# A tile table in another order of experts: by size, large and small in turn

## The chip, the cores and the metric

The kernel runs on one core of a Trainium2 chip. The metric is the device time of one execution in microseconds (us); the lower, the better. Times of the kernel before: a median of 4026.41 us over three runs, from 4015.87 to 4036.41.

## What is computed

A modulated projection, then a feed-forward layer with a mixture of experts, and the input added at the end. There are 8192 tokens of 512 values, 64 experts with a hidden width of 256, and eight experts for each token:

```python
y = clip(einsum('blc,oc->blo', x * styles, weight) * dcoefs + bias, -256, 256)
shared = (silu(y @ sh_gate_w) * (y @ sh_up_w)) @ sh_down_w
topk_idx, w = _route(y, router_w, e_bias)          # 8 of 64 experts for a token
fe = topk_idx.reshape(-1)
order = argsort(fe, stable=True)
tok = order // K
g = ragged_dot(y[tok], gate_w, group_sizes)        # one group of rows for each expert
u = ragged_dot(y[tok], up_w, group_sizes)
o = ragged_dot(silu(g) * u, down_w, group_sizes) * w.reshape(-1)[order][:, None]
routed = zeros_like(y).at[tok].add(o)
out = x + shared + routed
```

The order in which the groups are worked through does not matter to the sum. The scores have a bias for each expert that spreads widely, so the groups differ much in size, and many experts get no token at all.

## The kernel before

There are two stages, each a block of its own with one instruction stream for each engine and semaphores between them. The second begins when every engine has finished the first.

**First stage.** Sixteen blocks of 512 tokens. For each block TensorE makes y, the router's logits and the shared expert, in eight chunks `c` of 128 hidden columns: gate, up, and the down product of the chunk before. ScalarE takes SiLU and rounds to the high part, VectorE makes the hidden values (`hidden`, L688) and the low part (L30), because each operand is split in two. VectorE also finds each token's experts (`routing`), and POOL scatters each token's number and weight into a list in DRAM, one region of slots for each expert (L406). In the loop these scatters are paced by TensorE's chunks; in the last block they are not. `base - base0` counts the tokens of each expert, on all partitions alike.

In the last block VectorE also writes the **tile table** (`make_table`, L817 to L881), one row for each tile of 128 slots, tile `j` on a partition: 0 where the tile's slots begin, 1 the how-manieth used expert it belongs to (`order`), 2 its number, 3 whether it is the expert's first tile, 4 the number of tiles that must be done before the expert's place in the ring of weights is free, 5 the last group of four tiles, 6 whether the scatter must wait for all earlier ones. The rows come out of comparisons of each expert's running end (`end`) with `j`. So the experts follow one another by number. SyncE then adds the block's output store and the table's store, and the block ends.

**Second stage.** A loop over the table's tiles, four (`UN`) at a time. For each tile SyncE loads 128 slots of the list twice (`list_g`, later `list_s`, L981). POOL gathers the tokens' rows of y (L1036). TensorE turns them (L1090), multiplies by the expert's gate and up weights (12 matmuls, L1099), turns the hidden values (L1108) and multiplies by the down weights (6 matmuls, L1117). ScalarE weighs the result, and POOL adds the rows to the output in DRAM (L1052). The padding slots of a tile point to rows behind the output.

An expert's weights, 1.5 MB, are loaded once, ahead of its first tile, by three transfers on SyncE's queue between the lists (`weights`, L985 to L1000). Before them SyncE waits until the expert two before has been split and the one before has landed:

```python
sp.wait_ge(split, 3 * order + SPLIT_0 - 3)
...
sp.wait_ge(raw_gu_ld, 32 * order)
sp.wait_ge(raw_d_ld, 16 * order)
```

ScalarE casts them to the high part (L1186, `w_gu_h` and `w_dn_h`) and VectorE makes the low part (L30, `w_gu_l` and `w_dn_l`), both in the steps of the one or two tiles ahead of the expert's first, between those tiles' own work. TensorE's first gate/up matmul of an expert waits for all three parts. The first tile's scatter of an expert waits until all earlier adds have landed, since two experts can add to the same row.

Of the kernel before, what the change touches and what calls it, by code (L numbers as in the profile page):

```python
# [32 lines left out]
def build(nc, x, cond, cw, cbias, aff_w, aff_b, router_w, e_bias, gate_w, up_w, down_w,  # L33
# [33 lines left out]
    def sem(name):  # L67
        return top.enter_context(nc.semaphore(name))

    with top:  # L70
# [221 lines left out]
        with ExitStack() as tmp:  # L292
# [40 lines left out]
            dve_ent = sem("dve_ent")  # L333
            scattered = [sem("scattered0"), sem("scattered1")]
            tab_ok, tab_st, table_chain = sem("tab_ok"), sem("tab_st"), sem("table_chain")
            pool_split = sem("pool_split")
            steps = sem("route_steps")
            blk = tmp.enter_context(nc.Block())

            def rows(ap, q, t=None):  # L340

# [82 lines left out]
            def _(pe):  # L424
# [63 lines left out]
                def ranks(i, prep):  # L488
# [38 lines left out]
                def body(i, prep, v):  # L527
                    for c in range(NCH):
# [126 lines left out]
            def _(dve):  # L655
# [130 lines left out]

                def body(i, g, prep, v):
                    pieces = routing(i, g, v)
                    for c in range(NCH):
                        hidden(i, c)  # L790
                        if prep and c == 0:
                            take_cur(i + 1)
                        if prep and c in (0, 1):
                            x_low(i + 1, 2 * c, 1 - v)
                            x_low(i + 1, 2 * c + 1, 1 - v)
                        if prep and c == 5:
                            y_low(i + 1, 1 - v)
                        for _ in range((pieces_of if prep else pieces_of_last).get(c, 0)):
                            next(pieces, None)
                        if prep and c in (3, 4):  # L800
                            y_clip(i + 1, 2 * (c - 3))
                            y_clip(i + 1, 2 * (c - 3) + 1)
                        if not prep and c == 5:
                            make_table()
                    if prep:
                        logits(i + 1)
                    result(i)

                def make_table():

                    at = [0]

                    def small(shape, dt=F32):
                        n = int(np.prod(shape))
                        v = xin[:].rearrange("p t c -> p (t c)")[:, at[0]:at[0] + n]
                        at[0] += n
                        if dt is not F32:  # L817
                            v = v.bitcast(dt)
                        return v if len(shape) == 1 else v.rearrange("p (a b) -> p a b", b=shape[-1])


                    cnt, cnt_i = small([E]), small([E], I32)
                    tiles, used, one_e, end = (small([E + 1]) for _ in range(4))
                    nth = small([E + 1])
                    past, prod = small([TQ, E + 1]), small([TQ, E + 1])
                    jf, eid, start, order, tmp_q = (small([TQ]) for _ in range(5))
                    n_link = [0]
# [11 lines left out]

                    dve.wait_ge(dve_rank, NBLK)  # L840

                    nc.vector.memset(one_e, 1.0)
                    nc.vector.memset(tiles[:, E:E + 1], float(TQ * P))
                    nc.vector.memset(used[:, E:E + 1], 1.0)
                    link(nc.vector.tensor_tensor(cnt, base[:], base0[:], ALU.subtract))
# [12 lines left out]
                    link(nc.vector.tensor_tensor(prod, past, over_tiles(used), ALU.mult))  # L858
# [20 lines left out]
                    link(nc.vector.tensor_scalar(tab[:, :, 5], end[:, E - 1:E].to_broadcast([P, TQ]), -1.0, None, ALU.add))  # L879
# [476 lines left out]
```

## Time and profile before

| | us |
|---|---|
| median of three runs | 4026.41 |
| lowest and highest | 4015.87, 4036.41 |
| the profiled execution's own time | 4045.33 |
| its span, first to last instruction | 4043.6 |

The profile is of one execution, and its own time stands 18.9 us above the median. TensorE is busy for 96% of the span by the records; matmuls are pipelined and their ends are modelled, so short waits between them can be hidden in that number. The first stage's last additions begin at 1417.77 us of the span, and the second stage's first gate/up matmul at 1446.14.

### The profile page before, as it was taken

Reading aid. Unit: us, or ns where it says so; the run is one execution under the profiler, and the core shown is the slowest. Engines: PE = TensorE matmul, PEld = TensorE weight load, DVE = VectorE, ACT = ScalarE, POOL = GpSimd, SP = SyncE. Lnnn points to the kernel's source line nnn. Section 1 sums busy time; section 2 is a strip of 40 time slices with the busy share of each in tenths; the row PEclk is TensorE's granted clock in tenths of the full one; section 3 lists DMA queues with packets and bytes.
Section 4 is the critical chain, followed back from the end, with each engine's and each line's share of the span. In section 5 each row is a group of like instructions: output and inputs, shape, how many; then the busy total and the mean of one; then the engine's idle time right before and its main releaser. Section 6 shows DMA issues by size and latency. Waiting matters only on the chain.

```text
span 4043.6 us, 90661 instructions
## 1 busy us (share of the span) xinstructions
PE 3891.3 (96%) x19158; PEld 3190.3 (79%) x19159; DVE 1649.8 (41%) x3503; ACT 1444.2 (36%) x2807; POOL 1916.6 (47%) x1598
## 2 busy tenths in 40 slices
PE   7999999999999879999999999998899999999997
PEld 6888788888888658888888877886688888888886
DVE  4555555555555433333332333334433333333332
ACT  3222222222222123433433444445434343444333
POOL 1333333333333535555555555554455555555554
PEclk9999999999999889999999999999999999999998
DMA  5112211122111056666766666777776666676665
GB/s 175 42 48 58 64 43 43 48 58 63 42 42 50 24 107 114 124 116 112 138 115 114 126 133 125 125 128 194 168 119 123 116 125 114 126 127 125 114 113 104
DMA packets 372970, 408.94 MB, mean 101 GB/s; under 512 B 192457, under 2 KB 227409, under 8 KB 372881
## 3 DMA queue, kind: packets, MB, share of 16 engines
q0 software_dynamic: 135872, 280.60, 38.6%
q1 hardware_dynamic: 237010, 127.35, 12.4%
q8 instruction: 34, 0.56, 0.1%
q14 instruction: 54, 0.44, 0.1%
HBM read 228.83 MB, written 178.93 MB: 101 GB/s over the span
## 4 chain that ended last, share of the span: by engine, by line
PE 41%; DMA 9%; SPq 6%; issue 6%; DVE 0%; ACT 0%; POOLq 0%; DVEq 0%; ACTq 0%; POOL 0%
PE bank L1099 24%; PE bank L1117 12%; DMA out_dram<-o_rows,list_s 6%; SPq L946 4%; PE bank L1090 3%; PE bank L1108 2%; DMA list_g<-slot_list 2%; SPq L981 2%; DMA raw_d<-in_L_ffn_down_w_dram 1%; DMA raw_gu<-in_L_ffn_up_w_dram 1%; SPq L998 0%; DVE w_dn_l L30 0%; POOLq L946 0%; DMA list_s<-slot_list 0%; SPq L1000 0%
## 5 line engine op out<-in xcount | busy, mean ns | idle before, releaser
L1052 POOL DMA_INDIRECT out_dram<-o_rows,list_s x532 | 862.0, 1620 | 668.4 <-issue 352.5
L1258 DVE TENSOR_TENSOR e_hf<-bank,e_sg 128x256 f32<-128x256 f32 x532 | 225.8, 424 | 1669.0 <-ACT e_sg L1167 965.5
L406 POOL DMA_INDIRECT slot_list<-ent,pos x512 | 498.6, 974 | 860.6 <-PE bank L430 708.1
L1099 PE MATMUL bank<-w_gu_h,x_h 128*128 x2128 | 842.2, 396 | 33.9 <-DVE w_dn_l L30 31.3
L1099 PE MATMUL bank<-w_gu_h,x_l 128*128 x2128 | 837.5, 394 | 0.0
L1099 PE MATMUL bank<-w_gu_l,x_h 128*128 x2128 | 832.9, 391 | 0.0
L1036 POOL DMA_INDIRECT x_rows<-y_rows,list_g x536 | 536.9, 1002 | 563.0 <-issue 345.9
L1167 ACT ACTIVATE e_sg<-bank 128x256 f32<-128x256 f32 x532 | 204.6, 385 | 985.5 <-PE bank L1099 687.3
L1181 ACT ACTIVATE o_rows<-bank,list_s 128x512 f32<-128x512 f32 x532 | 367.0, 690 | 444.8 <-PE bank L1117 390.4
L1099 PEld LDWEIGHTS bank<-w_gu_h,x_h 128*128 128x128 f32 x2128 | 402.1, 189 | 130.8 <-issue 47.6
L1117 PE MATMUL bank<-w_dn_h,e_h_h 128*128 x1064 | 472.1, 444 | 4.8 <-DVE e_h_l L30 2.5
L1099 PEld LDWEIGHTS bank<-w_gu_h,x_l 128*128 128x128 f32 x2128 | 402.3, 189 | 91.1
L1099 PEld LDWEIGHTS bank<-w_gu_l,x_h 128*128 128x128 f32 x2128 | 402.4, 189 | 87.4
L1117 PE MATMUL bank<-w_dn_h,e_h_l 128*128 x1064 | 422.4, 397 | 0.0
L1117 PE MATMUL bank<-w_dn_l,e_h_h 128*128 x1064 | 419.8, 395 | 0.0
L30 DVE TENSOR_TENSOR x_l<-bank,x_h 128x512 fp32r<-128x512 f32 x534 | 369.1, 691 | 31.0 <-ACT x_h L1161 3.1
L1090 PEld LDWEIGHTS bank<-ident_r,x_rows 128*128 128x128 f32 x2136 | 240.0, 140 | 109.2 <-issue 25.7
L1161 ACT CAST x_h<-bank 128x512 fp32r<-128x512 f32 x534 | 313.5, 587 | 6.0 <-PE bank L1090 5.8
L1090 PE MATMUL bank<-ident_r,x_rows 128*128 128x128 f32 x2136 | 246.4, 239 | 35.8 <-DMA x_rows<-y_rows,list_g 35.6
L1117 PEld LDWEIGHTS bank<-w_dn_h,e_h_l 128*128 128x128 f32 x1064 | 200.8, 189 | 52.5
L616 ACT CAST h_h<-stage_d 128x512 fp32r<-128x512 f32 x128 | 79.4, 620 | 425.1 <-DVE stage_d L688 362.9
L1117 PEld LDWEIGHTS bank<-w_dn_h,e_h_h 128*128 128x128 f32 x1064 | 201.5, 189 | 33.9 <-issue 7.4
(203 smaller groups left out, 5711.2 us busy)
## 6 DMA issues: line engine op xcount, KB each, us to landing
xin<-in_x_dram SPq DMA_DIRECT2D x16, 1024.0 KB
y_rows<-yrow SPq DMA_DIRECT2D x64, 256.0 KB
stage_d<-in_x_dram SPq DMA_DIRECT2D x16, 1024.0 KB
out_dram<-stage_d SPq DMA_DIRECT2D x16, 1024.0 KB
raw_gu<-in_L_ffn_gate_w_dram SPq DMA_DIRECT2D x29, 512.0 KB
raw_gu<-in_L_ffn_up_w_dram SPq DMA_DIRECT2D x29, 512.0 KB
raw_d<-in_L_ffn_down_w_dram SPq DMA_DIRECT2D x29, 512.0 KB
list_g<-slot_list SPq DMA_DIRECT2D x536, 1.0 KB
```

What stands on the lines that cost most here:

```text
L30: return nc.vector.tensor_tensor(out, full, high.bitcast(F32), ALU.subtract)
L406: nc.gpsimd.indirect_dma_start(slots, bass.IndirectOffsetOnAxis(ap=pos[v][:, t, k:k + 1], axis=0), ent[v][:, t, k, :], None).then_inc(scat ...
L946: return eng.value_load(trow[0:1, bass.ds(j * FLD + f, 1)], min_val=0 if f != 5 else 4, max_val=top_val)
L1036: nc.gpsimd.indirect_dma_start(xg[u][:], None, y_rows, bass.IndirectOffsetOnAxis(ap=lg[u][:, 0:1].bitcast(U32), axis=0)).then_inc(x_ld[u], 16)
L1052: nc.gpsimd.indirect_dma_start(out, bass.IndirectOffsetOnAxis(ap=ls[u][:, 0:1].bitcast(U32), axis=0), og[u][:], None, compute_op=ALU.add). ...
L1090: last = nc.tensor.transpose(b_x[u % 2][:, k * P:(k + 1) * P].bitcast(F32R), xg[u][:, k * P:(k + 1) * P].bitcast(F32R), ident_r[:])
L1099: last = nc.tensor.matmul(b_gu[u % 2][:], xp[a][:, u % 2, k, :], wgu[b][:, bass.ds(place, 1), k, :].rearrange("p a n -> p (a n)"), start=( ...
L1117: last = nc.tensor.matmul(b_o[u % 2][:], hp[a][:, u % 2, k, :], wdn[b][:, bass.ds(place, 1), k, :].rearrange("p a n -> p (a n)"), start=(k ...
L1161: nc.scalar.copy(xp[0][:, u % 2, :, :].rearrange("p k t -> p (k t)"), b_x[u % 2][:]).then_inc(act_x, 1)
L1167: nc.scalar.activation(sg[:, u % 2, :], b_gu[u % 2][:, 0:H], ACT.Silu).then_inc(act_gu, 1)
L1181: nc.scalar.activation(og[u][:], b_o[u % 2][:], ACT.Copy, scale=ls[u][:, 1:2].bitcast(F32)).then_inc(act_do, 1)
L1258: nc.vector.tensor_tensor(hf[:, u % 2, :], b_gu[u % 2][:, H:2 * H], sg[:, u % 2, :], ALU.mult).then_inc(dve_gu, 1)
```

## The change

The tile table's order of experts is no longer their number. VectorE ranks the used experts by their count of tiles, ties by number, and gives rank `r` (0 the largest) the position `2r`, or `2n - 1 - 2r` where `2r` is not below the count `n` of used experts: the largest first, then the smallest, then the second largest, the second smallest, and so on. The rank is a sum over experts of a comparison, which a matmul takes across partitions: row `e` of `larger` says which experts come after expert `e`, and a matmul with ones adds the rows. A second matmul adds up the tiles of all experts that stand no later than each one, which gives the ends. The table's rows are then made as before, with a beginning and an end for each expert where the running end had been enough. The second stage is the same code.

`make_table` becomes a generator of three parts, which run behind chunks 5, 6 and 7 of the last block instead of all behind chunk 5.

```diff
+                def size_ranks():
+                    pe.wait_ge(dve_larger, 1)
+                    nc.tensor.matmul(misc[0][:, 0:E], ones[0:E, :], larger[0:E, :], start=True, stop=True).then_inc(pe_size_rank, 1)
+
+                def ends():
+                    pe.wait_ge(dve_before, 1)
+                    nc.tensor.matmul(misc[1][:, 0:E], tiles_wide[0:E, :], not_before[0:E, :], start=True,
+                                     stop=True).then_inc(pe_ends, 1)
...
+                        if not prep and c == NCH - 2:
+                            size_ranks()
+                        if not prep and c == NCH - 1:
+                            ends()
                     down(i, NCH - 1)
...
-                        if not prep and c == 5:
-                            make_table()
+                        if not prep and c >= 5:
+                            next(table_parts, None)
...
-                    link(nc.vector.tensor_tensor_scan(end, one_e, tiles, 0.0, ALU.mult, ALU.add))
-                    nc.vector.tensor_tensor_scan(nth, one_e, used, 0.0, ALU.mult, ALU.add)
-                    link(nc.vector.tensor_copy(jf, j_i[:]))
-
-                    link(nc.vector.tensor_tensor(past, over_tiles(end), over_experts(jf), ALU.is_le))
-                    nc.vector.tensor_reduce(eid, past, AX_X, ALU.add)
+
+                    nc.vector.tensor_reduce(n_used, used[:, 0:E], AX_X, ALU.add)
+                    nc.vector.tensor_reduce(total, tiles[:, 0:E], AX_X, ALU.add)
+                    link(nc.vector.scalar_tensor_tensor(out=key, in0=tiles[:, 0:E], scalar=-float(E), in1=iota_e[:],
+                                                        op0=ALU.mult, op1=ALU.add))
+                    link(nc.vector.tensor_tensor(prod_e, key, ident[:, 0:E], ALU.mult))
+                    link(nc.vector.tensor_reduce(key_col, prod_e, AX_X, ALU.add))
...
+                    link(nc.vector.tensor_scalar(tiles_wide, ones[:], tiles_col, None, ALU.mult))
+                    nc.vector.tensor_scalar(larger, key, key_col, None, ALU.is_gt).then_inc(dve_larger, 1)
+                    yield
+
+                    dve.wait_ge(pe_size_rank, 1)
+                    link(nc.vector.tensor_scalar(pos_e, misc[0][:, 0:E], 2.0, None, ALU.mult))
+                    nc.vector.tensor_scalar(prod_e, pos_e, n_used, None, ALU.is_ge)
+                    link(nc.vector.tensor_scalar(swap, pos_e, -2.0, -1.0, ALU.mult, ALU.add))
+                    link(nc.vector.tensor_scalar(swap, swap, n_used, n_used, ALU.add, ALU.add))
+                    link(nc.vector.tensor_tensor(swap, swap, prod_e, ALU.mult))
+                    link(nc.vector.tensor_tensor(pos_e, pos_e, swap, ALU.add))
...
+                    nc.vector.tensor_scalar(not_before, pos_e, pos_col, None, ALU.is_ge).then_inc(dve_before, 1)
+                    nc.vector.tensor_scalar(nth[:, 0:E], pos_e, 1.0, None, ALU.add)
...
+                    yield
+
+                    dve.wait_ge(pe_ends, 1)
+                    link(nc.vector.tensor_copy(end[:, 0:E], misc[1][:, 0:E]))
+                    link(nc.vector.tensor_tensor(begin, end, tiles, ALU.subtract))
+                    nc.vector.tensor_tensor(past, over_tiles(end), over_experts(jf), ALU.is_le)
+                    link(nc.vector.tensor_tensor(prod, over_tiles(begin), over_experts(jf), ALU.is_le))
+                    link(nc.vector.tensor_tensor(prod, prod, past, ALU.subtract))
+                    link(nc.vector.tensor_tensor(prod, prod, over_tiles(ids), ALU.mult))
+                    link(nc.vector.tensor_reduce(eid, prod, AX_X, ALU.add))
                     link(nc.vector.tensor_tensor(prod, past, over_tiles(tiles), ALU.mult))
```

VectorE at the end of the last block. Each row is a line of the file, the operation, the tile written and those read; `xin` holds all of the table's small tiles, `stage_d` the hidden values and later the output. Before, the table's last rows, then chunks 6 and 7, then the final additions (L696):

```order
L879 TENSOR_SCALAR tab<-xin 128x5
L880 TENSOR_SCALAR tab<-tab 128x5 [waits table_chain]
L688 TENSOR_TENSOR stage_d<-bank,sg 128x512 [waits pe_u,act_sg]
L30 TENSOR_TENSOR h_l<-stage_d,h_h 128x512 [waits act_hh]
L688 TENSOR_TENSOR stage_d<-bank,sg 128x512 [waits pe_u,act_sg]
L30 TENSOR_TENSOR h_l<-stage_d,h_h 128x512 [waits act_hh]
L696 TENSOR_TENSOR stage_d<-bank,stage_d 128x512 [waits pe_d,xres_ld]
```

Now, from the second piece's last rows on (L716 is the old L688, L724 the old L696):

```order
L896 TENSOR_SCALAR xin<-xin 128x1
L897 TENSOR_SCALAR xin<-xin 128x1
L716 TENSOR_TENSOR stage_d<-bank,sg 128x512 [waits pe_u,act_sg]
L30 TENSOR_TENSOR h_l<-stage_d,h_h 128x512 [waits act_hh]
L901 COPY xin<-bank 128x64 [waits pe_ends]
L902 TENSOR_TENSOR xin<-xin 128x65 [waits table_chain]
L903 TENSOR_TENSOR xin<-xin 128x325 [waits table_chain]
...
L931 TENSOR_SCALAR tab<-xin 128x5
L932 TENSOR_SCALAR tab<-tab 128x5 [waits table_chain]
L724 TENSOR_TENSOR stage_d<-bank,stage_d 128x512 [waits pe_d,xres_ld]
```

The 26 instructions from L901 to L932 have come to stand between chunk 7's low part and the final additions.

TensorE at chunk 7 of the last block (L445 is the old L430), now:

```order
L445 MATMUL bank<-sh_down_h,h_l 128x512
L518 MATMUL bank<-xin,ones 128x64 [waits dve_larger]
L445 MATMUL bank<-cols_h,sh_gate_h 128x512 [waits act_sg]
...
L445 MATMUL bank<-cols_h,sh_up_h 128x512 [waits dve_h]
...
L522 MATMUL bank<-xin 128x64 [waits dve_before]
L445 MATMUL bank<-sh_down_h,h_h 128x512 [waits dve_hl]
```

The two rows L518 and L522 are new; all else on TensorE, and everything on ScalarE, POOL and SyncE, stands in the order of before.

## Rows read from the trace of the kernel before

**Rows 1.** The page: its first line and TensorE's busy time.

```profile
span 4043.6 us, 90661 instructions
...
PE 3891.3 (96%) x19158; PEld 3190.3 (79%) x19159; DVE 1649.8 (41%) x3503; ACT 1444.2 (36%) x2807; POOL 1916.6 (47%) x1598
```

**Rows 2.** The waits: engine, line, releaser; us in total, times, longest.

```profile
ACT w_gu_h L1186 <- DMA raw_gu<-in_L_ffn_up_w_dram: 114.4, 29, 23.5
...
PE bank L1099 <- DVE w_dn_l L30: 31.3, 24, 2.1
```

**Rows 3.** The chain in order of time: start us, us, what.

```profile
1684.39 2.75 PE bank L1099 x12
...
1904.66 2.75 PE bank L1099 x12
```

**Rows 4.** Stretches, L1099 alone: length, busy (matmuls), granted clock, DMA share, GB/s.

```profile
1446.00:4000.00 2554.00, 1552.89 (x6348) 0.99 0.69 126
1679.30:1965.80 286.50, 177.46 (x732) 1.00 0.69 122
1965.80:1972.20 6.40, 3.02 (x12) 1.00 0.48 86
1972.20:2405.40 433.20, 267.68 (x1104) 1.00 0.69 120
2405.40:2429.20 23.80, 11.72 (x48) 0.93 0.72 153
2429.20:2463.30 34.10, 20.49 (x84) 1.00 0.69 142
2463.30:2615.70 152.40, 93.23 (x384) 1.00 0.70 123
2615.70:2780.40 164.70, 100.60 (x408) 0.99 0.72 136
2780.40:2929.70 149.30, 71.01 (x252) 0.91 0.76 190
2929.70:4000.00 1070.30, 660.54 (x2724) 1.00 0.68 121
```

**Rows 5.** The same view of the first six tiles of the dense stretch.

```profile
2780.40:2829.10 48.70, 22.53 (x72) 0.89 0.83 227
```

**Rows 6.** Timeline of SyncE's queue, 1950 to 1960: start us, us, what.

```profile
1950.96 0.40 SPq L998 DMA_DIRECT2D raw_gu<-in_L_ffn_gate_w_dram  x1
...
1954.89 0.58 SPq L981 DMA_DIRECT2D list_g<-slot_list  x1
...
1959.67 0.40 SPq L998 DMA_DIRECT2D raw_gu<-in_L_ffn_gate_w_dram  x1
```

**Rows 7.** Timeline of ScalarE, 1958 to 1965 (in brackets: idle before, releaser).

```profile
1958.52 1.48 ACT L1186 CAST w_gu_h<-raw_gu  x1 [1.58 <-DMA raw_gu<-in_L_ffn_up_w_dram]
...
1964.99 1.48 ACT L1186 CAST w_gu_h<-raw_gu  x1 [1.90 <-DMA raw_gu<-in_L_ffn_up_w_dram]
```

**Rows 8.** Timeline of VectorE at the table and the last block's end.

```profile
1376.64 0.11 DVE L842 MEMSET xin<- 128x65 f32 x1
...
1379.42 0.49 DVE L856 TENSOR_TENSOR xin<-xin 128x325 f32<-128x325 f32 x1
...
1384.90 0.21 DVE L880 TENSOR_SCALAR tab<-tab 128x5 int32<-128x5 int32 x1
...
1417.77 2.48 DVE L696 TENSOR_TENSOR stage_d<-bank,stage_d 128x512 f32<-128x512 f32 x4 [3.79 <-PE bank L430]
```

**Rows 9.** Timeline of TensorE at the last block's chunk 7.

```profile
1387.43 0.50 PE L430 MATMUL bank<-cols_h,sh_up_h 128*128 128x512 f32 x1 [3.54 <-issue]
```

**Rows 10.** A stretch behind it, all of TensorE; columns as in rows 4.

```profile
1390.00:1411.00 21.00, 6.05 (x12) 0.58 0.02 1
```

**Rows 11.** Timelines: POOL's last scatter, SyncE's first load of the next stage.

```profile
1405.67 0.96 POOL L406 DMA_INDIRECT slot_list<-ent,pos  x1 [0.30 <-issue]
...
1426.83 0.25 SPq L976 DMA_DIRECT2D trow<-tile_table  x1
```

More of the change, by code:

```diff
@@ L335, in build @@
             tab_ok, tab_st, table_chain = sem("tab_ok"), sem("tab_st"), sem("table_chain")
+            dve_larger, pe_size_rank, dve_before, pe_ends = (sem("dve_larger"), sem("pe_size_rank"), sem("dve_before"),
+                                                             sem("pe_ends"))
             pool_split = sem("pool_split")
@@ L338, in build, with small @@
             blk = tmp.enter_context(nc.Block())
+            at = [0]
+            def small(shape, dt=F32):
+                n = int(np.prod(shape)) * (2 if dt is BF16 else 4) // 4
+                v = xin[:].rearrange("p t c -> p (t c)")[:, at[0]:at[0] + n]
+                at[0] += n
+                if dt is not F32:
+                    v = v.bitcast(dt)
+                return v if len(shape) == 1 else v.rearrange("p (a b) -> p a b", b=shape[-1])
+            larger, not_before = small([E], BF16), small([E], BF16)
+            tiles_wide = small([P], BF16)
             def rows(ap, q, t=None):
@@ L788, in body @@
                     pieces = routing(i, g, v)
+                    table_parts = make_table()
                     for c in range(NCH):
@@ L809, in make_table @@
                 def make_table():
[L811 to L819, printed above, removed]
                     cnt, cnt_i = small([E]), small([E], I32)
-                    tiles, used, one_e, end = (small([E + 1]) for _ in range(4))
+                    tiles, used, end, begin, ids = (small([E + 1]) for _ in range(5))
                     nth = small([E + 1])
+                    key, prod_e, pos_e, swap = (small([E]) for _ in range(4))
+                    total, n_used, key_col, pos_col, tiles_col = (small([1]) for _ in range(5))
                     past, prod = small([TQ, E + 1]), small([TQ, E + 1])
@@ L840, in make_table @@
                     dve.wait_ge(dve_rank, NBLK)
-                    nc.vector.memset(one_e, 1.0)
                     nc.vector.memset(tiles[:, E:E + 1], float(TQ * P))
                     nc.vector.memset(used[:, E:E + 1], 1.0)
+                    nc.vector.memset(ids[:, E:E + 1], float(E))
+                    nc.vector.tensor_copy(ids[:, 0:E], iota_e[:])
+                    nc.vector.tensor_copy(jf, j_i[:])
                     link(nc.vector.tensor_tensor(cnt, base[:], base0[:], ALU.subtract))
@@ new lines, in make_table @@
+                    nc.vector.tensor_reduce(total, tiles[:, 0:E], AX_X, ALU.add)
[3 more added lines that the diff above has]
+                    link(nc.vector.tensor_reduce(key_col, prod_e, AX_X, ALU.add))
+                    link(nc.vector.tensor_tensor(prod_e, tiles[:, 0:E], ident[:, 0:E], ALU.mult))
@@ new lines, in make_table @@
+                    link(nc.vector.tensor_reduce(tiles_col, prod_e, AX_X, ALU.add))
+                    link(nc.vector.tensor_scalar(tiles_wide, ones[:], tiles_col, None, ALU.mult))
[4 more added lines that the diff above has]
+                    nc.vector.tensor_scalar(prod_e, pos_e, n_used, None, ALU.is_ge)
@@ new lines, in make_table @@
+                    link(nc.vector.tensor_scalar(swap, pos_e, -2.0, -1.0, ALU.mult, ALU.add))
+                    link(nc.vector.tensor_scalar(swap, swap, n_used, n_used, ALU.add, ALU.add))
+                    link(nc.vector.tensor_tensor(swap, swap, prod_e, ALU.mult))
+                    link(nc.vector.tensor_tensor(pos_e, pos_e, swap, ALU.add))
+                    link(nc.vector.tensor_tensor(prod_e, pos_e, ident[:, 0:E], ALU.mult))
+                    link(nc.vector.tensor_reduce(pos_col, prod_e, AX_X, ALU.add))
@@ new lines, in make_table @@
+                    nc.vector.tensor_scalar(not_before, pos_e, pos_col, None, ALU.is_ge).then_inc(dve_before, 1)
+                    nc.vector.tensor_scalar(nth[:, 0:E], pos_e, 1.0, None, ALU.add)
+                    nc.vector.tensor_scalar(nth[:, E:E + 1], n_used, 1.0, None, ALU.add)
+                    nc.vector.tensor_scalar(end[:, E:E + 1], total, float(TQ * P), None, ALU.add)
+                    yield
+                    dve.wait_ge(pe_ends, 1)
+                    link(nc.vector.tensor_copy(end[:, 0:E], misc[1][:, 0:E]))
@@ L877, in make_table @@
                     nc.vector.tensor_copy(tab[:, :, 4], start)
-                    link(nc.vector.tensor_scalar(tab[:, :, 5], end[:, E - 1:E].to_broadcast([P, TQ]), -1.0, None, ALU.add))
+                    link(nc.vector.tensor_scalar(tab[:, :, 5], total.to_broadcast([P, TQ]), -1.0, None, ALU.add))
                     nc.vector.tensor_scalar(tab[:, :, 5], tab[:, :, 5], UN.bit_length() - 1, None,
```

## The prediction

> **What bounds the kernel now.** I read the page for its span, then the waits, the chain, a table of stretches, and last the timelines of one expert change and of the hand-over between the stages. The profiled execution spans 4043.6 us, and TensorE is the bound nearly all of it [rows 1]. In the second stage one tile of 128 rows repeats evenly: from the chain's piece at 1684.39 to the one at 1904.66 there are 47 tiles, so 220.27 / 47 = 4.687 us for a tile [rows 3]. Whatever a stretch takes beyond 4.687 us times its tiles (a tile is 12 gate/up matmuls, so the table's count divided by 12) is a loss. The whole loop up to the padding tiles is 529 tiles in 2554.0 us, 2479.4 us of them at the even pace: 74.6 us are lost [rows 4].
>
> The table says where. A stretch there begins with an expert's first tile, so it also holds the wait for the next expert's weights. Ten stretches of long experts (one of 61, the 61 and 31 together, 32, and the six from 2929.7 on) lose 0.6, 2.0, 2.4 and 6.4 us: 11.4 us, or 1.14 us a change. The 21 tiles between 2780.4 and 2929.7, which belong to twelve experts, lose 149.3 - 98.4 = 50.9 us, at a granted clock of 0.91 against 1.00 on either side [rows 4]. Its first six tiles, six one-tile experts, lose 48.7 - 28.1 = 20.6 us, 3.4 us each [rows 5]. The waits name the cause: ScalarE stands before its weight casts until the gate/up weights land, and TensorE stands behind VectorE's last weight split [rows 2].
>
> **The order.** The reference's routing of these inputs uses 28 of 64 experts; tiles of each, in order of number: 50 61 1 61 31 4 7 32 14 20 1 1 1 1 1 1 2 1 1 2 6 3 37 37 38 22 29 64, with three padding tiles behind. The change makes it 64 1 61 1 61 1 50 1 38 1 37 1 37 1 32 1 31 1 29 2 22 2 20 3 14 4 7 6. No tile and no weight load is added or removed, so only the losses at the changes move.
>
> **What a change costs in the new order.** One stretch of before is the new pattern already: a one-tile expert between two of 61 tiles. SyncE issues its load at 1950.96 and the next expert's at 1959.67, 8.7 us later, because the second waits for the first to land, although SyncE stood behind its next list at 1954.89 [rows 6]. ScalarE's casts start 7.6 and 5.3 us after those issues [rows 7]. TensorE's next tile starts at 1972.2, 7.2 us after the second cast, and the one-tile stretch loses 6.4 - 4.7 = 1.7 us [rows 4]. Waits behind it: the list issues queued on SyncE, and so the gathers of later tiles; the 61 tiles after it share a stretch that loses 1.0 us a change, so nothing lasting is handed on.
>
> The sum by rows 4, each kind at the row it is nearest to:
> - The first expert: the rows after it lose 75.7 us in sum, so the first 50 tiles come out 74.6 - 75.7 = -1.1; I keep that. Ten more long experts (61 down to 22 tiles) at 1.14: 11.4 us.
> - Nine one-tile experts at 1.7: 15.3 us. Bounds: 1.1 (a long change) and 3.4 [rows 5].
> - Eight of 20 to 2 tiles. Two of 2 tiles at 1.7; 3 and 4 tiles at the 5.1 us that the 4-tile expert loses (23.8 - 18.7); 7 and 6 at 1.3 (34.1 - 32.8); 14 and 20 at 2.65 (164.7 - 159.4 for both). That is 3.4 + 10.2 + 2.6 + 5.3 = 21.5 us. Bounds: 1.1 and 5.1 each.
>
> Together 47.1 us against 74.6: **27.5 us less**.
>
> The Trainium skill (DMA: Bandwidth & Descriptors, Specifications) puts the fabric ceiling of the sixteen engines at 435 GB/s, by which 1.5 MiB of weights would take an estimated 3.6 us. The rows show 8.7 us between the issues, beside gathers and adds. By the page's figure the second load of a pair would not be held up, the nine losses of 1.7 would go, and the time would be about 3985; I go by the rows.
>
> **What the table costs.** VectorE's table goes from 32 instructions to 57, in three pieces, behind the hidden values of chunks 5, 6 and 7 of the last block. By rows 8 the first 13 of before take 1379.42 - 1376.64 = 2.78 us, 0.21 each, and those from the L856 product to the end 5.7 us. So piece one (19) is 4.1 us, piece two (12) 2.6 us, and piece three is the old 5.7 plus two small and five 325-column instructions at 0.2 and 0.5, 8.6 us. In sum 15.3 us for 8.5. What lies where:
> - The old table, 8.5 us ahead of chunk 6's hidden values, made TensorE stand 3.54 us before chunk 7's up matmuls [rows 9]. With 4.1 us there that goes.
> - The third piece now stands ahead of the final additions. Before, these began at 1417.77, after VectorE had stood 3.8 us behind its last split [rows 8]; now 8.6 us after: 4.8 us later, 1.3 net of the 3.54.
> - Two matmuls of 64 columns on TensorE wait for VectorE. Even at a 512-column row's 0.39 us they are 0.8 us, and piece one is ready when TensorE finishes chunk 5's down products. Queued behind the first is chunk 7's gate.
>
> The cover would be POOL's unpaced scatters, the last of which ends at 1406.6 [rows 11]; the block can't end before them. But from the additions to the next stage's first load it is 1426.83 - 1417.77 = 9.1 us [rows 8, 11], and without the slow stretch described next the additions would start near 1400. That chain ends behind POOL's, so nothing hides the 1.3 us: I take +1.3. Upper bound: +4.8, if TensorE's 3.54 was on no path.
>
> Lower bound: between 1390 and 1411 TensorE got only 12 matmuls done in 21.0 us [rows 10], 18 us more than 12 at 0.23 us each; ScalarE was held too. It ended about 4 us after the last scatter [rows 11]. If the new order lets TensorE get through chunk 7's up matmuls before it, up to 18 us come back. The own time of this execution, 4045.33 us, is 18.9 us above the median of the runs, 4026.41, about the size of this stretch; so I take it to belong to the profiled execution alone, and to be the same before and after.
>
> **Sum.** 4045.33 - 27.5 + 1.3 = 4019.1 against the profiled execution's own time; the same 26.2 off the median gives 4000. A measurement of this kernel can tell about 0.5% (20 us) from no change.
>
> **Rivals.**
> - *Little comes of it.* Loads now come in fourteen pairs. If the second of each finds the engines as the run of small experts does, one-tile experts lose 3.4 instead of 1.7: 47.1 + 9 x 1.7 = 62.4, gain 11 after the table, 4015. For it: only one pair was ever seen, and the 4-tile expert, 23 us after another load, still lost 5.1. Against: after 29 to 61 tiles every queue is level again [rows 4]. 0.29, with all between 4006 and 4046.
> - *Slower.* Each first tile's scatter waits until all earlier adds have landed, and each load shares the DMA engines with gathers and adds. If the backlog of one pair lasts into the next, each change costs what it does in the dense stretch, 50.9 / 12 = 4.2: 28 x 4.2 = 119, 45 us more with the table, 4072. It decides at 74.6 / 28 = 2.7 us a change for no gain, at 3.4 for slower. Against: between pairs lie 20 to 64 tiles, 94 to 300 us. 0.07. The Trainium skill (DMA: Bandwidth & Descriptors, Queues, rings and completion order) has each engine take turns between queues by packets, which is such a sharing.
> - *More.* Every change at 1.1 to 1.7: -1.1 + 11.4 + 17 x 1.7 = 39, gain 34 after the table, 3992; with the second loads of the pairs never held up 4000 - 9 x 1.7 = 3985; with the slow stretch of 18 us in the timed runs too and now escaped 3974. 0.16.
>
> **How the numbers follow.** The forecast (gain 20 to 32 us, 3994 to 4006) has 0.48; with *more* the chance of faster is 0.64, of the same 0.29, of slower 0.07. The range leaves out *slower* and the edges of the other two: 3970 to 4018.
>
> **What would show it.** Right: the first 64 tiles, then one tile, then 61, in counts of gate/up matmuls by stretch; one-tile stretches near 6.4 us with the second load's issue some 8.7 us after the first; no stretch with a clock near 0.91 for 150 us; the 2- to 7-tile experts at the end the dearest; TensorE without its 3.54 us wait, and the final additions some 8 to 9 us behind the last split. Wrong: one-tile stretches at 8 us or more, gathers late for many tiles after a pair, or a hand-over of the stages later by more than 5 us.

## The result, and the profile after

The changed kernel takes 4013.57 us, the median of 20 runs (4006.60 to 4028.52), against 4026.43 us of the kernel before in the same session (20 runs, 4014.39 to 4040.42). The ratio is 0.9969, with a 95% interval of 0.9960 to 0.9979: 12.9 us less (8.5 to 16.1). The forecast was 26.2 us less. So the way was right and the size was not: under half of it came, and less than the 0.5% from which the prediction calls a change faster.

The profiled execution of the changed kernel has an own time of 4009.08 us. Line numbers are 52 higher in the second stage: the gate/up matmuls stand in L1151, SyncE's weight loads in L1050 and L1052, ScalarE's weight casts in L1238. The page's first line and TensorE's busy time answer to [rows 1]:

```profile
span 4007.4 us, 90688 instructions
...
PE 3875.7 (97%) x19160; PEld 3183.2 (79%) x19161; DVE 1655.2 (41%) x3528; ACT 1443.1 (36%) x2807; POOL 1916.4 (48%) x1598
```

The waits (engine, line, releaser; us in total, times, longest) answer to [rows 2]. The first row holds the wait of 36.1 us for the very first load, which lies at the start of the stage, ahead of the loop; of before it was 23.5.

```profile
ACT w_gu_h L1238 <- DMA raw_gu<-in_L_ffn_up_w_dram: 99.5, 28, 36.1
...
PE bank L1151 <- DVE w_dn_l L30: 29.8, 20, 2.2
```

Without that first one ScalarE waited 114.4 - 23.5 = 90.9 us for weights before, and 99.5 - 36.1 = 63.4 us now. Where TensorE lost time is told by the stretches, which are cut at the experts' first tiles as in [rows 4] (length, busy and matmuls of L1151, weight loads, granted clock, DMA share, GB/s). The first row is the whole loop of 529 tiles, the second a one-tile expert, the third the 61 tiles after it, the next eight the other one-tile experts, and the last the 34 tiles of the experts of 3, 14, 4, 7 and 6 tiles:

```profile
1427.00:3962.70 2535.70, 1550.07 (x6349) 1196.04 (x6349) 1.00 0.69 127
1726.20:1733.20 7.00, 3.05 (x13) 2.22 (x13) 1.00 0.48 106
1733.20:2021.00 287.80, 178.95 (x732) 138.33 (x733) 0.99 0.68 121
2021.00:2028.10 7.10, 3.05 (x12) 2.17 (x12) 1.00 0.46 102
2314.30:2323.90 9.60, 3.00 (x13) 2.19 (x13) 1.00 0.62 139
2560.30:2568.30 8.00, 3.00 (x13) 2.14 (x13) 1.00 0.64 146
2746.80:2753.20 6.40, 3.04 (x13) 2.20 (x13) 1.00 0.51 110
2927.20:2934.20 7.00, 3.00 (x12) 2.16 (x12) 1.00 0.44 94
3109.60:3115.80 6.20, 3.02 (x13) 2.20 (x13) 1.00 0.45 99
3266.20:3273.20 7.00, 3.05 (x13) 2.22 (x13) 1.00 0.61 121
3420.70:3427.60 6.90, 3.05 (x13) 2.21 (x13) 1.00 0.48 95
3782.10:3962.70 180.60, 100.97 (x409) 77.38 (x409) 0.98 0.71 143
```

The loop lost 2535.7 - 2479.4 = 56.3 us, where [rows 4] had 74.6: 18.3 us less, not 27.5. The nine one-tile stretches are 65.2 us long; at 4.687 us a tile they would be 42.2, so they lose 23.0 us, 2.6 each, where the forecast had 15.3. The stretch of 61 tiles loses 1.9, the last five experts 180.6 - 159.4 = 21.2. Two of the nine, 9.6 and 8.0 us, reach the 8 us that the prediction named as a sign of being wrong. No stretch has a clock near the 0.91 of the old order's run of small experts.

The dearest pair shows how its second load is held. SyncE's queue, then ScalarE's casts (start us, us, what; in brackets the idle time before and its releaser), to be laid beside [rows 6] and [rows 7]:

```profile
2299.09 0.40 SPq L1050 DMA_DIRECT2D raw_gu<-in_L_ffn_gate_w_dram  x1
...
2303.07 0.35 SPq L1033 DMA_DIRECT2D list_g<-slot_list  x1
2309.85 0.41 SPq L1050 DMA_DIRECT2D raw_gu<-in_L_ffn_gate_w_dram  x1
```

```profile
2306.90 1.48 ACT L1238 CAST w_gu_h<-raw_gu  x1 [1.26 <-DMA raw_gu<-in_L_ffn_up_w_dram]
...
2315.93 1.48 ACT L1238 CAST w_gu_h<-raw_gu  x1 [4.45 <-DMA raw_gu<-in_L_ffn_up_w_dram]
```

The second load is issued 10.76 us after the first (8.7 in the one pair of before), its cast starts 9.03 us after the first cast, and the stretch 2314.3 to 2323.9 takes 9.6 us, so 4.9 are lost. SyncE's waits over the loop name who holds it there:

```profile
SPq L998 <- DMA out_dram<-o_rows,list_s: 468.9, 374, 7.2
SPq L1048 <- DMA raw_d<-in_L_ffn_down_w_dram: 11.5, 9, 3.2
SPq L1046 <- DMA raw_gu<-in_L_ffn_up_w_dram: 1.6, 4, 0.8
```

The last two are the wait for the expert before to land, where it ended last: 13 times. The first row is the wait for earlier additions to the output ahead of each `list_s`, which SyncE has at most tiles (374 times). The loads have their place in that sequence of lists and waits, and this place is the other thing that decides when they start.

### The profile page after: what moved, and what is told of

It is laid out like the page before. It is cut to its first block, busy times and chain, and to the rows that moved or that the text cites. A ratio compares the mean times of both kernels' runs of the same rounds, so it can differ in the third digit from the quotient of the medians.

```text
span 4007.4 us, 90688 instructions
## 1 busy us (share of the span) xinstructions
PE 3875.7 (97%) x19160; PEld 3183.2 (79%) x19161; DVE 1655.2 (41%) x3528; ACT 1443.1 (36%) x2807; POOL 1916.4 (48%) x1598
## 4 chain that ended last, share of the span: by engine, by line
PE 38%; DMA 14%; SPq 6%; issue 5%; ACT 0%; DVE 0%; POOLq 0%; DVEq 0%; ACTq 0%; POOL 0%
PE bank L1151 23%; PE bank L1169 11%; DMA out_dram<-o_rows,list_s 8%; SPq L998 3%; DMA list_g<-slot_list 3%; PE bank L1142 2%; PE bank L1160 2%; DMA raw_d<-in_L_ffn_down_w_dram 2%; SPq L1033 1%; DMA raw_gu<-in_L_ffn_up_w_dram 1%; SPq L1050 1%; DVE w_dn_l L30 0%; POOLq L998 0%; ACT w_dn_h L1238 0%; DMA list_s<-slot_list 0%
## 5 line engine op out<-in xcount | busy, mean ns | idle before, releaser
L1151 PE MATMUL bank<-w_gu_h,x_h 128*128 x2128 | 841.8, 396 | 31.6 <-DVE w_dn_l L30 29.8
L1151 PE MATMUL bank<-w_gu_h,x_l 128*128 x2128 | 837.2, 393 | 0.0
L1151 PE MATMUL bank<-w_gu_l,x_h 128*128 x2128 | 832.4, 391 | 0.0
L1151 PEld LDWEIGHTS bank<-w_gu_h,x_h 128*128 128x128 f32 x2128 | 401.8, 189 | 126.7 <-issue 43.5
L1151 PEld LDWEIGHTS bank<-w_gu_h,x_l 128*128 128x128 f32 x2128 | 402.2, 189 | 90.9
L1151 PEld LDWEIGHTS bank<-w_gu_l,x_h 128*128 128x128 f32 x2128 | 402.4, 189 | 87.6
L1169 PEld LDWEIGHTS bank<-w_dn_h,e_h_l 128*128 128x128 f32 x1064 | 200.2, 188 | 52.3
```

The source lines that it names most:

```text
L1151: last = nc.tensor.matmul(b_gu[u % 2][:], xp[a][:, u % 2, k, :], wgu[b][:, bass.ds(place, 1), k, :].rearrange("p a n -> p (a n)"), start=( ...
L1169: last = nc.tensor.matmul(b_o[u % 2][:], hp[a][:, u % 2, k, :], wdn[b][:, bass.ds(place, 1), k, :].rearrange("p a n -> p (a n)"), start=(k ...
```

## The experiments

A loss below is the length from the first expert's first gate/up matmul to the first padding tile, less 529 tiles at 4.687 us. Each time is the median of its session, beside the median of the kernel before in the same session. The ratio is taken from all runs of both, and differs by up to 0.0005 from the quotient of the two medians. The loss is that of one profiled execution; the last part of this section shows how far it scatters.

| kernel | order | median, us | before, us | ratio (95%) | loop loss, us |
|---|---|---|---|---|---|
| before | number | 4026.43 | - | 1 | 74.6 |
| changed | size, in turn | 4013.57 | 4026.43 | 0.9969 (0.9960 to 0.9979) | 56.3 |
| new table code alone | number | 4023.75 | 4022.30 | 1.0005 (0.9993 to 1.0016) | 73.8 |
| no landing wait | size, in turn | 3999.35 | 4022.30 | 0.9948 (0.9927 to 0.9968) | 43.6 |
| earlier loads | size, in turn | 4004.14 | 4022.30 | 0.9954 (0.9938 to 0.9971) | 44.5 |
| earlier loads | number | 4023.96 | 4022.30 | 1.0006 (0.9995 to 1.0017) | 69.9 |
| both | size, in turn | 3987.07 | 4023.73 | 0.9905 (0.9891 to 0.9920) | 30.6 |
| both | number | 4021.42 | 4023.73 | 0.9992 (0.9982 to 1.0002) | 65.4 |
| no landing wait | number | 4014.32 | 4023.73 | 0.9980 (0.9968 to 0.9992) | 62.8 |
| sorted, not in turn | size, falling | 4025.00 | 4023.73 | 1.0007 (0.9998 to 1.0015) | 61.0 |

**The new table code with the old order.** The key comes from `used` instead of `tiles`, and the rank isn't doubled:

```diff
-link(nc.vector.scalar_tensor_tensor(out=key, in0=tiles[:, 0:E], scalar=-float(E), in1=iota_e[:],
+link(nc.vector.scalar_tensor_tensor(out=key, in0=used[:, 0:E], scalar=-float(E), in1=iota_e[:],
...
-link(nc.vector.tensor_scalar(pos_e, misc[0][:, 0:E], 2.0, None, ALU.mult))
+link(nc.vector.tensor_scalar(pos_e, misc[0][:, 0:E], 1.0, None, ALU.mult))
```

> The new table code in its three pieces, but with the experts ranked by their number (key from `used` instead of `tiles`, positions not doubled), so that the order of the tiles is that of the kernel before. It prices the table code and the hand-over alone. Theory H (the loop gives 16.6 us in every run, as the two traces show, and the new table costs 3.7 us in the timed runs): about 4030 us, 0.1% over the kernel before. Rival (the table costs nothing and the loop gives only 12.9 us in timed runs): 4026 us, level with it. In the trace the losses at the starts of experts sum to 74 to 76 us either way; if the stretch of 18 us at the hand-over is missing in this trace too, it went with the code of the table and not with the order.

Ratio 1.0005: the new table code costs about 2 us (-3 to +6, so it is not told from nothing), and what the kernel gained is the order's, 0.9969 / 1.0005 = 0.9964, some 14.5 us. The loop lost as before:

```profile
1436.00:3989.20 2553.20, 1549.35 (x6348) 1195.11 (x6349) 0.99 0.68 126
```

**No landing wait.** The two halves of the raw buffer get semaphores of their own, so that SyncE can issue an expert's loads while the last ones are under way. ScalarE waits on both, since it needs the counts of either half:

```diff
-sp.wait_ge(raw_gu_ld, 32 * order)
-sp.wait_ge(raw_d_ld, 16 * order)
...
+for h in range(2):
...
+    with sp.If(half > 0 if h else half < 1):
+        for n, w in enumerate((gate_w, up_w)):
+            sp.dma_start(raw[0][:, h, :, n * H:(n + 1) * H],
+                         w[bass.ds(e, 1)].rearrange("e (k p) h -> p (e k) h", p=P)).then_inc(raw_gu_ld[h], 16)
...
+def landed(s, each, order):
...
+    act.wait_ge(s[0], (order >> 1) * each + each)
+    act.nop(nofuse=True)
+    act.wait_ge(s[1], ((order + 1) >> 1) * each)
...
-act.wait_ge(raw_gu_ld, 32 * order + 32)
+landed(raw_gu_ld, 32, order)
```

> The changed kernel, but SyncE no longer waits for the landing of an expert's weights before it issues the next expert's: the two halves of the raw buffer get semaphores of their own. Theory A (the wait holds the second load of a pair, 8.7 to 10.8 us behind the first): the second issue comes under 3 us behind the first, the losses of the nine one-tile experts fall from 22.8 to under 8 us, and the time is 3993 to 4002 us. Rival B (the DMA engines carry all they can while two loads, the gathers and the additions run): the issues close up, but both loads land when the second lands now, the losses stay at 20 us or move to the long experts' starts, and the time is 4010 to 4017 us.

The ratio is 0.9948 against the changed kernel's 0.9969: 8.5 us less by these two, though their intervals touch. The losses of the nine one-tile experts are 13.1 us, below all seven profiles of the changed kernel (17.8 to 23.0, at the end of this section); the others are nearly as they were. So the wait was real, but theory A had only a part of it: 13.1 us stayed, and the issues did not close up to 3 us. The pair shown above, in this kernel:

```profile
2297.15 0.39 SPq L1049 DMA_DIRECT2D raw_gu<-in_L_ffn_gate_w_dram  x1
...
2300.81 0.35 SPq L1034 DMA_DIRECT2D list_g<-slot_list  x1
2303.71 0.39 SPq L1049 DMA_DIRECT2D raw_gu<-in_L_ffn_gate_w_dram  x1
```

They are 6.56 us apart instead of 10.76; over the nine pairs it is 7.7 us instead of 9.4 on average. What is left I put down to the place of the loads behind each tile's lists on SyncE, which the next edit tries. Rival B, the full engines, has no support here: from first issue to landing the second load of a pair takes 7.9 us on average, and it took 8.0 with the wait.

**Loads one tile earlier.**

```diff
-if not known or n >= 2:
-    weights(n - 1)
+if not known or n >= 1:
+    weights(n)
```

> The changed kernel with every load of weights issued one tile (4.69 us) earlier in SyncE's queue. By the losses at entry (time from issue to cast, plus 7.3 us, less the lead) each loss falls by up to 4.69 us, not under its floor near 0 to 1: one-tile experts from 22.8 to about 3, the last six experts from 22.2 to about 5, long ones from 11.9 to about 8, so 58 to about 18 us of loss and a time of 3970 to 3980 us. Rival B (DMA engines full, so that an earlier issue only meets the transfers of the tile before): losses of 45 us or more, 4000 to 4013 us.

44.5 us of loss and 4004 us lie at the edge of what rival B gave, but not for its reason. By kinds the long experts fall from 11.9 to 4.0 us and the one-tile experts stay at 23.3, while ScalarE hardly waits for weights any more (1.9 us in the loop). Its timeline at the first pair shows a new wait:

```profile
1726.68 1.06 ACT L1238 CAST w_dn_h<-raw_d  x1
1729.64 0.69 ACT L1233 ACTIVATE o_rows<-bank,list_s 128x512 f32<-128x512 f32 x1 [1.90 <-DMA list_s<-slot_list]
1731.38 1.48 ACT L1238 CAST w_gu_h<-raw_gu  x1 [1.05 <-issue]
```

ScalarE stands before weighing a tile's result, because the list with its weights (`list_s`) is late. SyncE issues that list behind the load, and the load still waits for the first one of the pair to land:

```profile
1720.32 0.40 SPq L1050 DMA_DIRECT2D raw_gu<-in_L_ffn_gate_w_dram  x1
...
1721.55 0.39 SPq L1052 DMA_DIRECT2D raw_d<-in_L_ffn_down_w_dram  x1
1723.03 0.36 SPq L1033 DMA_DIRECT2D list_s<-slot_list  x1
```

The list is not only issued late, it also lands late: by the semaphore counts in the trace it has landed at 1729.62, 6.6 us after its issue and 0.2 us after the load ahead of it (1729.45). All 28 lists issued right behind an expert's load do so in this kernel: they take 6.2 us (median; 5.2 to 9.0) and land 0.2 to 1.3 us after the load, where the others take 1.7 us. ScalarE has such a wait at all nine one-tile experts, 1.2 to 2.2 us each and 15.2 in sum; in the changed kernel there is none at this place. The second cast, queued behind on ScalarE, starts no earlier for all the early load. Whether the list would come sooner ahead of the load, or on another queue, was not tried.

**The same in the old order.**

> The kernel before (experts by number) with every load issued one tile earlier in SyncE's queue. If the order by size and the earlier issue buy the same thing (lead of the load), most of the 74.7 us of loss go here too: 25 to 40 us left, 3977 to 3992 us, and the order is worth under 8 us on top of it. Rival (in the old order neighbours of few tiles make the load's own duration the limit, which no earlier issue mends): 50 us or more left, 4000 us or more, so that order and earlier issue add up.

Ratio 1.0006, nothing: the rival's side, and beyond it. Long experts lost 2.7 instead of 11.4 us, but the run of small ones took longer: 155.3 us against 149.3 for its 21 tiles. Within that run ScalarE stands eleven times for a late list, 2.0 to 6.8 us each and 47.0 in sum, and goes on 0.02 to 0.11 us after it has landed. So the order does not merely buy the earlier start.

**Both edits.**

> The changed kernel with both edits: SyncE doesn't wait for the landing of the expert before, and each load is issued one tile earlier. Theory A2 (the load's lead is what the losses hang on; alone, the earlier load put SyncE's wait ahead of the scatter lists, which ScalarE then waited for, and the missing wait alone left the lead short): the waits of ScalarE for raw_gu and for list_s both go, the losses fall from 58 to 18 to 26 us, about 8 of it at the one-tile experts (by the pace of two conversions in a row, 5.8 to 6.2 us apart against 4.69 of a tile), and the time is 3972 to 3982 us. Rival B (the DMA engines are full): the waits for raw_gu or for the scatter lists stay, 40 us or more of loss, 3995 to 4010 us.

Ratio 0.9905, 37 us under the kernel before by the medians: the fastest kernel here, though 5 us short of the window that theory A2 gave. The loop lost 30.6 us:

```profile
1429.60:3939.60 2510.00, 1546.71 (x6348) 1193.50 (x6348) 1.00 0.69 128
```

One-tile experts lose 9.2 us in sum, long ones 3.2, and SyncE waits for no landing any more. ScalarE's waits for the list at the nine pairs are gone (one of 0.57 us is left), and the one-tile loss is 14.1 us less than with the earlier load alone. The DMA share is the 0.69 of the changed kernel, and the same bytes came sooner, so rival B, at 40 us of loss or more, has fallen. What is left of a pair looks like the pace of two splits in a row: TensorE still stands 18.1 us in the loop, 14 times, before an expert's first tile for VectorE's last split. VectorE at the first pair:

```profile
1725.41 2.36 DVE L30 TENSOR_TENSOR w_gu_l<-raw_gu,w_gu_h  x2 [0.23 <-issue]
1727.69 1.22 DVE L30 TENSOR_TENSOR w_dn_l<-raw_d,w_dn_h  x1
1728.89 0.42 DVE L1317 TENSOR_TENSOR e_hf<-bank,e_sg 128x256 f32<-128x256 f32 x1
1729.37 0.69 DVE L30 TENSOR_TENSOR x_l<-bank,x_h 128x512 fp32r<-128x512 f32 x1
1729.97 0.41 DVE L30 TENSOR_TENSOR e_h_l<-bank,e_h_h 128x256 fp32r<-128x256 f32 x1
```

The five rows are one split and one tile's own work, 5.0 us from 1725.41 to 1730.38 without a gap between them, where a tile has 4.69. That this is the floor of a pair is not shown: nothing was tried on it. A list that is late still costs something, mostly at the last five experts; ScalarE's waits in the loop:

```profile
ACT o_rows L1232 <- issue: 13.1, 5, 3.9
...
ACT o_rows L1232 <- DMA list_s<-slot_list: 7.9, 3, 4.4
```

**Both edits in the old order.**

> The kernel before (experts by number) with the same two edits. If what the order spreads out is the loads alone, the losses go here as they do in the new order: 20 to 27 us, 3975 to 3985 us, and the order is worth nothing once the loads are free. Rival (neighbouring small experts are also bound by the conversion on ScalarE and VectorE, 5.8 us or more for each against 4.69 of a tile): 1.2 to 3 us for each of some thirteen neighbouring small experts, 35 to 50 us of loss, 3993 to 4008 us, so that the order stays worth 12 to 25 us.

Ratio 0.9992, no gain: the rival was right in kind, but too mild. The waits of SyncE, and ScalarE's timeline in the run of small experts:

```profile
SPq L991 <- DVE w_dn_l L30: 19.1, 6, 6.1
```

```profile
2760.38 1.08 ACT L1185 CAST w_dn_h<-raw_d  x1
2768.10 0.69 ACT L1180 ACTIVATE o_rows<-bank,list_s 128x512 f32<-128x512 f32 x1 [6.64 <-issue]
```

With neighbours of one tile there are two raw halves for three loads in flight. SyncE waits until VectorE has split the expert two before (L991), and the lists queue up behind it. The view names no releaser for the 6.64 us of ScalarE, but the semaphore counts do: its list, issued at 2762.82 behind a load, has landed at 2768.03, 0.07 us before ScalarE goes on. Part of that is again the list's landing with the load, 5.2 us after its issue. In the alternating order SyncE has no such wait for a split. So the order is worth 0.9905 / 0.9992 = 0.9913 here, 35 us by the ratios, against 14.5 with the loads as they were.

**The landing wait alone, in the old order.**

> The kernel before with SyncE's landing wait removed and nothing else. In the new order the same edit took 14 us of loss in the trace (58.1 to 43.7). If the wait costs each small expert that follows another expert closely, the old order with its fourteen neighbouring small experts gets more: 74.7 to 50 to 56 us, 4001 to 4008 us. If those neighbours are held by the gathers and by the conversion instead, 65 us or more is left, 4014 us or more.

62.8 us of loss and a ratio of 0.9980: 8 us, between the two, and about what the wait costs in the new order (0.9948 / 0.9969, 8.5 us). So the times give no sign that small neighbours pay more for it. The run of small experts takes 139.7 us against 149.3. The lower granted clock of that run does not go with its length: it is 0.91 in the 149.3 us, 0.93 in these 139.7, and 0.95 with both edits, where the run takes 151.0.

**Sorted, not in turn.** The rank isn't doubled; the key stays that of the sizes:

```diff
-link(nc.vector.tensor_scalar(pos_e, misc[0][:, 0:E], 2.0, None, ALU.mult))
+link(nc.vector.tensor_scalar(pos_e, misc[0][:, 0:E], 1.0, None, ALU.mult))
```

> The changed kernel with the experts in plain descending order of tiles (positions not doubled): the same table code, no alternation. It prices the alternation against sorting alone. By the losses of the run of one-tile experts in the old order (2.8 to 4.4 us each) the nine at the end lose 28 to 34 us, the two of 2 and those of 3 to 14 tiles 15 to 20, the long ones 1.0 to 1.2 each, 12: together 56 to 66 us, 4012 to 4023 us, 0 to 9 us slower than the alternation. Rival (alternation is what pays): 75 us or more, level with the kernel before or slower than it.

Ratio 1.0007, level with the new table code alone: the time is the rival's, the loss of the one trace (61.0 us) is not; that execution was the fastest of its twelve. The nine one-tile experts at the end:

```profile
3890.80:3967.00 76.20, 32.38 (x108) 22.82 (x107) 0.91 0.83 228
```

76.2 - 42.2 = 34.0 us, 3.8 each, at a clock of 0.91 again. Sorting alone brings nothing that the timed runs can tell; the turns do.

**More profiles of the same two kernels.** Two of before, six of the changed kernel, unchanged.

> The kernel before, unchanged, profiled once more: how far do two executions differ where the changed kernel's gain is read? If the 18 us at the hand-over (first gate/up multiplication at 1446.1 us, 1427.0 in the changed kernel) belonged to the one profiled execution, the first multiplication comes at 1427 to 1436 us here. If it is the old table's, at 1440 us or later. The losses of the loop: 72 to 77 us if one execution speaks for all; if they scatter by more than 4 us, part of the gap between 16.6 us (traces) and 12.9 us (times) is scatter.

> The kernel before, a third profile, expected as the second: first multiplication at 1427 to 1436 us, losses of 72 to 77 us.

> The changed kernel, unchanged, profiled once more. First gate/up multiplication at 1427 to 1436 us and losses of 56 to 60 us if the first profile is typical; losses of 61 to 64 us if the timed gain of 12.9 us is what the loop gives as a rule.

> The changed kernel, a third profile, expected as the second: first multiplication at 1427 to 1436 us, losses of 56 to 64 us.

> The changed kernel, a fourth profile. Open is why three profiles show 16 to 22 us less loss in the loop and the timed median only 12.9 us. An execution near the timed median (4011 to 4018 us) tells: its first gate/up multiplication at 1432 us or later with losses near 54 us if the hand-over eats the difference; at 1426 us with losses of 60 us or more if the loop's losses scatter upward.

> The changed kernel, a fifth profile, expected as the fourth.

> The changed kernel, a sixth profile, expected as the fourth.

> The changed kernel, a seventh profile, expected as the fourth.

| execution | own time, us | first gate/up matmul, us | loop loss, us | nine one-tile experts, us |
|---|---|---|---|---|
| before, first | 4045.33 | 1446.1 | 74.6 | 30.0 |
| before, second and third | 4022.07, 4027.83 | 1424.0, 1430.6 | 73.8, 73.1 | 29.2, 29.1 |
| changed, first | 4009.08 | 1427.0 | 56.3 | 23.0 |
| changed, second to fourth | 4002.09, 4002.30, 4008.76 | 1425.8, 1425.9, 1432.5 | 50.5, 52.2, 49.9 | 18.0, 19.6, 17.8 |
| changed, fifth to seventh | 3998.72, 4009.80, 4018.42 | 1430.5, 1427.6, 1435.2 | 44.0, 56.3, 57.0 | 18.1, 20.5, 21.8 |

Both places scatter. The slowest of the seven is late at both (1435.2 and 57.0), so the two expected readings for an execution above the timed median each have half of it. The mean loss is 73.8 us before and 52.3 us changed: 21.5 us less.

The hand-over in the second profile of before: VectorE's last split and its additions, POOL's last scatter, SyncE's first load, and behind them the same four in the changed kernel's first profile.

```profile
1382.57 0.69 DVE L30 TENSOR_TENSOR h_l<-stage_d,h_h 128x512 fp32r<-128x512 f32 x1 [0.69 <-ACT h_h L616]
1386.79 2.48 DVE L696 TENSOR_TENSOR stage_d<-bank,stage_d 128x512 f32<-128x512 f32 x4 [3.53 <-PE bank L430]
1398.31 0.96 POOL L406 DMA_INDIRECT slot_list<-ent,pos  x1 [0.30 <-issue]
1404.54 0.25 SPq L976 DMA_DIRECT2D trow<-tile_table  x1
```

```profile
1381.41 0.69 DVE L30 TENSOR_TENSOR h_l<-stage_d,h_h 128x512 fp32r<-128x512 f32 x1 [0.69 <-ACT h_h L644]
1391.70 2.48 DVE L724 TENSOR_TENSOR stage_d<-bank,stage_d 128x512 f32<-128x512 f32 x4
1398.89 0.96 POOL L421 DMA_INDIRECT slot_list<-ent,pos  x1 [0.30 <-issue]
1407.48 0.25 SPq L1028 DMA_DIRECT2D trow<-tile_table  x1
```

Neither has the stall of [rows 10]. The additions come 4.2 us behind the split in the one and 10.3 in the other. The next stage's first load stands 1404.54 - 1399.27 = 5.3 us behind the last scatter's end with the old table, 1407.48 - 1399.85 = 7.6 with the new one.

## Why the prediction was half right

**The even pace and the bound** held: the changed loop is 529 tiles at 4.687 us plus losses, as before.

**The order moves only losses** held. With the order alone undone the loop lost 73.8 us again and the time went back. That 4013.57 lies between the stated 3970 and 4018 us is owed to the breadth of that range.

**Nine one-tile experts at 1.7 us: this step failed.** They lost 23.0 us in the profiled execution and 19.8 in the mean of seven (2.2 each), not 15.3. The hold was the stated one: in all 63 pairs of the seven profiles the second load is issued 0.32 us after the first has landed. But the size came from one pair, and a pair isn't one number: the 63 lose 1.1 to 4.9 us. The time between the two issues, 8.8 to 11.8 us, tells only a part of it: pairs 9.0 to 9.2 us apart lose anything from 1.1 to 2.7, and the three that lose more than 4 are 10.8 to 11.8 apart. Nor does the whole loss hang on the hold, as the prediction's 3985 us took it: without the wait 13.1 us were left. The bounds that the prediction gave, 1.1 and 3.4, held the mean. The rival *little comes of it*, at 3.4 each, overdid this term, and its 4015 us is nearest to the time by luck.

**The other losses** were sized well: ten long experts 11.9 us in the first profile and 11.8 in the mean of seven, against 11.4; the eight of 20 to 2 tiles 22.2 and 21.0 against 21.5, the last five of them the dearest. The first 64 tiles came out at -0.3 in the mean, not -1.1. Padding tiles were left out of the sum; they lose 0.1 us before and 1.4 in the mean now, where a 6-tile expert stands ahead of them instead of one of 64.

**The table at +1.3 us** was near, by a route that was not quite so. VectorE's third piece took 1391.79 - 1382.89 = 8.9 us (8.6 forecast), the additions came 9.6 us behind the last split's end (8 to 9 forecast), and TensorE's wait before chunk 7's up matmuls went [rows 9]. But the 3.54 us of that wait, which the sum took off, belonged to the one execution with the stall; in the two other profiles of before it is 1.8. The second profile of before has:

```profile
1378.05 0.50 PE L430 MATMUL bank<-cols_h,sh_up_h 128*128 128x512 f32 x1 [1.83 <-DVE stage_d L688]
```

The path from the additions to the next stage was also misread. [Rows 8, 11] had the next stage's first load 9.1 us behind the additions only because the 18 us stall had let POOL finish first. In executions without it the load comes 15 to 18 us behind them, after POOL's last scatter: 6.2 us behind that scatter's end on average in five profiles with the old table (5.0 to 7.1), 8.0 in twelve with the new (6.5 to 9.2). The additions stand some 3 us later against the scatters than with the old table (8.6 us ahead of the last one's end instead of 11.6, in the mean); 1.8 reach the next stage.

**The slow stretch belongs to one execution**, as taken. In the 17 other profiles the first gate/up matmul comes at 1424.0 to 1436.0 us with either table; 1446.1 was not seen again. The part of *more* that would have escaped it has fallen.

**The figure of 3.6 us.** By the Trainium skill (DMA: Bandwidth & Descriptors, Specifications) an expert's weights would take an estimated 3.6 us, and second loads would not be held up. The trace differs: the measured median from the issue of the last of an expert's three transfers to its landing is 7.6 us in the changed kernel, and every second load was held. The measurement decides.

**What stays open.** By the profiles the change should give 21.5 - 1.3 - 1.8 = 18.4 us; the timed medians give 12.9 (8.5 to 16.1). Of the 13.3 us by which the forecast missed, 6.0 are the loop's (27.5 against 21.5), 4.5 of them the one-tile experts' (19.8 against 15.3); 1.3 are the padding tiles', and 0.5 the table's. The last 5.5 are not settled. Executions of one kernel scatter by 9 us at the hand-over and 13 us in the loop, and seven profiles and twenty timed runs need not share a mean. In the two sessions of the later profiles, six executions of the changed kernel have a mean of 4006.7 us, and four of before (4022.07, 4027.83, 4015.38 and 4021.99) one of 4021.8: 15.1 us less, inside the timed interval, so scatter may be all of it.

## What to carry to other kernels

A loss that the profile shows once is one draw: look for every place that resembles it, take the spread, and put the sum nearer its middle than the one row. Spreading out bursts is worth little while something else in the same queue serializes them: here the order gave 14.5 us, and with the wait for landing gone and the loads a tile earlier 35. Before moving an issue ahead in a queue, look at what now stands behind it: the earlier load alone lost its gain at one-tile experts to a late list of 1 KB, which landed only with the 1.5 MB issued ahead of it.

## What the runs showed of the hardware

An expert's 1.5 MB in three transfers lands some 8.8 us after its first issue (1.2 us of issue, then the 7.6 us median), beside gathers and additions that keep the engines' share at 0.69 over the loop. A list of 1 KB issued right behind such a load on the same queue takes a median of 6.3 us to land in the changed kernel, 1.8 us elsewhere. Two profiles of the same kernel differ by 13 us in the loop's loss (44.0 and 57.0) at a granted clock of 0.99 to 1.00. And one execution in eighteen had TensorE nearly still for some 18 us at the hand-over; what did that is not known.
